# Last layer norm regrouped, head products in one multiplication a tile, more filler matmuls at TensorE's waits

**Trace summary.** One profiled execution on the slowest core, in us unless ns is written; L12 is line 12 of the kernel. 1 busy time (PEld: TensorE's weight loads), 2 busy tenths in 40 slices (PEclk: granted clock), 3 DMA queues, 4 the chain that ended last, 5 costly groups with the idle time before them and its releaser, 6 DMA issues.

```text
span 419.6 us, 9151 instructions
## 1 busy us (share of the span) xinstructions
PE 407.9 (97%) x3611; PEld 330.9 (79%) x3611; DVE 325.7 (78%) x608; ACT 239.7 (57%) x463; POOL 175.0 (42%) x106
## 2 busy tenths in 40 slices
PE   8999999999999999999999999999799999999997
PEld 7787767676678787776666766677699999999997
DVE  5589688888876888768997776557559899998883
ACT  5776464445545545454455766526477947767650
POOL 1566008888575666348887698206000000000000
PEclk9999999999999999999999999999989999999999
DMA  6962000000000000010003000797004626650000
GB/s 209 278 189 62 0 2 2 2 2 0 2 2 2 1 2 2 2 51 2 2 2 102 2 2 2 278 377 243 2 0 150 209 72 215 215 211 1 2 2 25
DMA packets 19737, 30.63 MB, mean 73 GB/s; under 512 B 2480, under 2 KB 16048, under 8 KB 19696
## 3 DMA queue, kind: packets, MB, share of 16 engines
q1 hardware_dynamic: 19616, 29.79, 21.3%
q0 software_dynamic: 80, 0.26, 0.2%
HBM read 29.79 MB, written 0.26 MB: 72 GB/s over the span
## 4 chain that ended last, share of the span: by engine, by line
PE 90%; DVE 4%; ACT 2%; POOL 1%; issue 1%; DVEq 0%; POOLq 0%
PE bank L1463 15%; PE bank L1448 12%; PE bank L1353 11%; PE bank L1330 7%; PE bank L1701 6%; PE bank L1702 6%; PE bank L1706 6%; PE bank L1363 4%; PE bank L1723 3%; PE bank L1724 3%; PE bank L1726 3%; PE bank L1557 2%; PE bank L1338 2%; ACT v L710 1%; PE bank L1280 1%
## 5 line engine op out<-in xcount | busy, mean ns | idle before, releaser
L963 DVE TENSOR_REDUCE mx<-bank 128x1 f32<-128x512 f32 (+1 forms) x144 | 87.5, 658 | 17.5 <-PE bank L1363 17.2
L1019 DVE TENSOR_TENSOR ering<-bank,mb 128x512 f32<-128x512 f32 (+1 forms) x128 | 79.4, 664 | 20.6 <-PE bank L1448 15.9
L761 ACT ACTIVATE ering<-ering 128x512 f32<-128x512 f32 (+1 forms) x128 | 74.3, 614 | 22.4 <-DVE ering L1019 22.3
L627 POOL TENSOR_TENSOR esum<-esum,ering 128x1024 f32<-128x1024 f32 (+1 forms) x32 | 74.4, 2325 | 15.4 <-ACT ering L761 12.8
L627 POOL TENSOR_TENSOR esum_odd<-esum_odd,ering 128x1024 f32<-128x1024 f32 (+1 forms) x26 | 61.1, 2350 | 24.2 <-ACT ering L761 22.7
L1463 PE MATMUL bank<-ering,v 128*64 128x256 f32 (+1 forms) x560 | 69.1, 386 | 0.0
L1448 PE MATMUL bank<-qh,ks 64*128 64x256 f32 (+1 forms) x560 | 63.5, 287 | 0.9 <-DVE ering L1019 0.8
L716 ACT ACTIVATE ks<-bank 128x512 fp32r<-128x512 f32 (+1 forms) x36 | 20.8, 576 | 67.3 <-PE bank L1353 67.1
L1448 PEld LDWEIGHTS bank<-qh,ks 64*128 64x128 f32 (+1 forms) x560 | 48.3, 184 | 9.3 <-issue 7.9
L1463 PEld LDWEIGHTS bank<-ering,v 128*64 128x64 f32 (+1 forms) x560 | 36.9, 136 | 23.3 <-issue 5.7
L1701 PE MATMUL bank<-xh,gu_l 128*128 128x256 f32 x180 | 48.2, 289 | 0.0
(11 more groups left out here) (230 smaller groups left out, 812.3 us busy)
## 6 DMA issues: line engine op xcount, KB each, us to landing
wgu<-exp_wgu SPq DMA_DIRECT2D x8, 1408.0 KB, 6.8
wd<-exp_wd SPq DMA_DIRECT2D x8, 640.0 KB, 7.3
wdt_s<-wdT SPq DMA_DIRECT2D x2, 1024.0 KB, 7.2
wgu<-base_wgu SPq DMA_DIRECT2D x1, 1408.0 KB, 6.6
raw<-ctxT SPq DMA_DIRECT2D x4, 256.0 KB, 3.5
raw<-ctxT SPq DMA_DIRECT2D x2, 512.0 KB, 5.4
wdk<-wdT SPq DMA_DIRECT2D x1, 1024.0 KB, 5.2
wd<-exp_wd SPq DMA_DIRECT2D x16, 64.0 KB, 7.1
```

Of the source, the lines that this page charges most:

```text
L627: pool.tensor_tensor(acc_e, acc_e, ering[n % RING][0:r, :, part, :], ALU.add).then_inc(summed, 1)
L761: act.activation(e, e, ACT.Exp, scale=XD ** -0.5).then_inc(e_ready, 1)
L963: dve.tensor_reduce(mx[:, k, c:c + 1], bank_at["look", p, c, k][:, 0:keys_of(c)], AX_X, ALU.max).then_inc(pr_max, 1)
L1019: dve.tensor_tensor(ering[u % RING][0:r, h, 0:n, :], bank_at["scores", u, h][0:r, 0:n * T].rearrange("p (n t) -> p n t", n=n), top_of, ALU ...
```

**Starting point.**

- time, median of 3 runs: 420.61 us (420.53 to 420.78)
- profiled execution: 422.17 us, its span 419.6 us
- TensorE busy (weight loads beside it): 407.9 us, 97% (330.9 us)
- VectorE busy: 325.7 us, 78%
- ScalarE busy: 239.7 us, 57%
- GpSimd busy: 175.0 us, 42%
- mean granted TensorE clock: 0.995 of full
- the chain that ended last: PE 90%, DVE 4%, ACT 2%

**Computes.**

```
def _layernorm(x, axis=-1, eps=1e-05):
    m = jnp.mean(x, axis=axis, keepdims=True)
    v = jnp.var(x, axis=axis, keepdims=True)
    return (x - m) / jnp.sqrt(v + eps)
...
        y = jnp.einsum('bhqk,bhkd->bhqd', att, v)
        y = y.transpose(0, 2, 1, 3).reshape(b, t, c)
        return y @ Wc
...
        base_y = _swiglu_mlp(xt, base_wgu, base_wd, I)
        logits = xt @ gate_w
        ...
        for e in range(E):
            ye = _swiglu_mlp(xt, exp_wgu[e], exp_wd[e], I)
            out = out + cw[:, e:e + 1] * ye
...
    x = x + _L0_attn_ref(_layernorm(x, axis=-1), ...)
    x = x + _L0_ffn_ref(_layernorm(x, axis=-1), ...)
```

**Modification.** Each tile's head outputs are multiplied by the reciprocal sums in one instruction, not two, with the heads in another order, which the rows of Wc follow on the host. The last layer norm calls `layernorm`: statistics of both tiles, then both normalisations. The filler matmuls at TensorE's waits go to bank 2, which nothing reads at that time: 10 and 5 ahead of the two products by Wc (none before), 16 and 2 ahead of the two transposes (3 and 10 before), and 5 behind them, as before.

```
--- before.py
+++ after.py
@@ -307,7 +307,7 @@
             "x_in", "wdt_in", "up_in", "qw_in", "cw_in", "kw_in", "vw_in", "misc_in"))
         raw_in = [sem(f"raw_in{i}") for i in range(len(RAW))]
         ffn_in = [sem(f"ffn_in{i}") for i in range(NSLOT)]
-        wc_in, beside_ready = sem("wc_in"), sem("beside_ready")
+        wc_in = sem("wc_in")
         wout_in = sem("wout_in")
         out_done, tab_in, gsel_ready = sem("out_done"), sem("tab_in"), sem("gsel_ready")
         const_ready, bd_zero, bd_ready = sem("const_ready"), sem("bd_zero"), sem("bd_ready")
@@ -1123,12 +1123,10 @@
                 dve.wait_ge(y2_done, i + 1)
                 link(dve.transpose(yt[:, qt, :, :].rearrange("p b j -> p (b j)"), bank[YB[qt]][:, :]))
                 link(dve.reciprocal(rdy[:, qt, :], yt[:, qt, :, AD]))
-                heads = yt[:, qt, :, 0:AD].rearrange("p (a b k) d -> p b a k d", a=2, b=2)
-                sums = rdy[:, qt, :].rearrange("p (a b k j) -> p b a k j", a=2, b=2, j=1).broadcast_to([P, 2, 2, 4, AD])
-                beside = yc[:, qt, :, :].rearrange("p (a k) (b d) -> p b a k d", a=2, b=2)
-                dve.tensor_tensor(beside[:, 0], heads[:, 0], sums[:, 0], ALU.mult).then_inc(beside_ready, 1)
-                link(dve.tensor_tensor(beside[:, 1], heads[:, 1], sums[:, 1], ALU.mult))
-                dve.wait_ge(beside_ready, i + 1)
+                heads = yt[:, qt, :, 0:AD].rearrange("p (b k) d -> p b k d", b=2)
+                sums = rdy[:, qt, :].rearrange("p (b k j) -> p b k j", b=2, j=1).broadcast_to([P, 2, 8, AD])
+                beside = yc[:, qt, :, :].rearrange("p k (b d) -> p b k d", b=2)
+                link(dve.tensor_tensor(beside, heads, sums, ALU.mult))
                 dve.transpose(y2[:, qt, :, :].rearrange("p g q -> p (g q)"), yc[:, qt, :, :].rearrange("p b j -> p (b j)")).then_inc(y2_ready, 1)
 
             rotary(1)
@@ -1152,15 +1150,7 @@
             normalise_heads(0)
             normalise_heads(1)
 
-            for i, tt in enumerate(tile_order(2)):
-                dve.wait_ge(o2_done, i + 1)
-                link(dve.tensor_tensor(xs[:, tt, :], bank[O2[tt]][:, 0:C], xs[:, tt, :], ALU.add))
-                link(dve.bn_stats(st[:, tt, :], xs[:, tt, :]))
-                dve.bn_aggr(ag[:, tt, :], st[:, tt, :]).then_inc(ln_ready, 1)
-                dve.wait_ge(sd_ready, TT * 2 + i + 1)
-                link(dve.reciprocal(rs[:, tt:tt + 1], sd[:, tt:tt + 1]))
-                dve.tensor_scalar(xn[:, tt, :], xs[:, tt, :], ag[:, tt, 0:1], rs[:, tt:tt + 1],
-                                  ALU.subtract, ALU.mult).then_inc(xn_ready, 1)
+            layernorm(2, xs, xn, added=(bank[O2[0]], bank[O2[1]]), added_done=o2_done)
             for i in range(TT):
                 dve.wait_ge(xh_ready, (1, len(TURNED))[i])
                 dve.tensor_tensor(turned_part(xl, i, 0, CC), turned_bank(i, 0, CC), turned_part(xh, i, 0, CC).bitcast(F32),
@@ -1662,6 +1652,7 @@
             outputs2(2)
             pe.wait_ge(wc_in, 16)
             for i, tt in enumerate(tile_order(2)):
+                keep_busy(bank[2], (10, 5)[i])
                 pe.wait_ge(y2_ready, i + 1)
                 for g in range(AG // 2):
                     ins = mm(bank[O2[tt]][:, 0:C], y2[:, tt, g, :], wc[:, g, :], start=(g == 0), stop=(g == AG // 2 - 1))
@@ -1669,12 +1660,12 @@
 
 
             for i, tt in enumerate(tile_order(2)):
-                keep_busy(bank[1], (3, 10)[i])
+                keep_busy(bank[2], (16, 2)[i])
                 pe.wait_ge(xn_ready, TT * 2 + i + 1)
                 for ct in range(CC):
                     ins = pe.transpose(XT[i][:, ct * P:(ct + 1) * P], xn[:, tt, ct * P:(ct + 1) * P], ident[:, :])
                 ins.then_inc(xt_done, 1)
-            keep_busy(bank[1], 5)
+            keep_busy(bank[2], 5)
 
             def gate_up(e):
                 for i in range(ICH):
@@ -1765,7 +1756,7 @@
         "w_k": two_parts(g["L0_xattn_w_k"]), "w_v": two_parts(g["L0_xattn_w_v"]), "w_out": g["L0_xattn_w_out"], "b_out": g["L0_xattn_b_out"],
         "wdT0": heads_by_parity(g["L0_attn_Wq_down"]), "wdT1": heads_by_parity(g["L0_attn_Wk_down"]), "wdT2": g["L0_attn_Wv_down"].T,
         "up0": g["L0_attn_Wq_up_c"], "up1": g["L0_attn_Wq_up_e"], "up2": g["L0_attn_Wk_up_c"],
-        "up3": g["L0_attn_Wk_up_e"], "up4": g["L0_attn_Wv_up"], "w_c": g["L0_attn_Wc"].reshape(2, 2, 4, AD, C).transpose(2, 1, 3, 0, 4).reshape(P, AG // 2, C),
+        "up3": g["L0_attn_Wk_up_e"], "up4": g["L0_attn_Wv_up"], "w_c": g["L0_attn_Wc"].reshape(2, 2, 4, AD, C).transpose(2, 0, 3, 1, 4).reshape(P, AG // 2, C),
         "gate_w": g["L0_ffn_gate_w"], "base_wgu": g["L0_ffn_base_wgu"], "base_wd": g["L0_ffn_base_wd"],
         "exp_wgu": g["L0_ffn_exp_wgu"], "exp_wd": g["L0_ffn_exp_wd"],
         "rope": rope_tables(),
```

**Estimate beforehand.** VectorE was taken to bound the kernel around the change, from 297.5 to 305.4, and TensorE from 306 to the end. 0.5 + 1.7 − 0.1 = 2.1 us of gain gave 418.5 us, range 417.8 to 420.1.

**After the run.** About level: a run takes 0.32% less time than it did.

The changed kernel takes 419.89 us, the median of 18 executions (419.76 to 420.06). The kernel before takes 420.80 us beside it (18 executions, 420.53 to 422.32). The ratio of the two is 0.9968, 95% interval 0.9959 to 0.9976, or about 1.35 us. That is more than the 0.9 us between the medians, because the ratio goes by the means and the executions of before fall into two groups: 11 lie between 420.53 and 420.97 us (mean 420.74), 7 between 421.89 and 422.32 us (mean 422.09). The 18 executions of the changed kernel are all in one group. A profile shows one execution of many; the one of the kernel before (422.17 us) belongs to the upper group.

A forecast was written before the change was run, and what follows sets the result against it.

The forecast's parts named there:

- One multiplication of twice the size saves 0.06 us a tile: VectorE's two half multiplications, 0.48 us, become one of about 0.42: some 0.06 us a tile, 0.1 in all.
- The regrouped layer norm hides two round trips of 0.36 us and gives 0.3 us back at the second projection: Last layer norm: VectorE's idle waits for ScalarE's square root, 0.7 us, vanish; the second tile's projection wait returns 0.3 us.
- Fillers hardly delay real work: TensorE's gaps before the experts: fillers of at most 0.13 us each end about when the awaited tiles are ready.
- its case in which the clock still falls and only 0.5 us stays: The clock drop isn't caused by these gaps, or only moves: 420.1 us, no change; chance of same 0.13.
- The clock then stays full, which gives 1.7 us less 0.1 for a wait: First expert products at full clock take about 1.7 us less; waiting for the turned tile's subtracted low part costs 0.1.
- The strongest way to the other side: The 33 fillers end after their tiles, each set delaying the chain some 0.4 us, clock still falls: 421.6 us; slower 0.04.
- the chain's 0.5 us: Net gain of about 0.5 us on the VectorE chain, from the multiplications and the regrouped layer norm.

**Why the prediction was right in direction and its gain over twice too large.**

The forecast was 418.5 us, a gain of 2.1; measured were 419.89 us and a gain of 0.9 in the median. The time lies in the range given (417.8 to 420.1), at its upper end. The 18 timed executions of the kernel before form two groups, 11 at a mean of 420.74 us and 7 at 422.09 us; the median lies in the lower one. Further runs with their granted clock, sorted by it, show what each part does:

| kernel, executions at full clock | mean | of all |
|---|---|---|
| before | 420.78 us | 32 of 70 |
| new fillers alone | 420.72 us (one more at 422.74 left out) | 12 of 12 |
| layer norm regrouped alone | 420.94 us | 2 of 12 |
| both VectorE changes, old fillers | 420.83 us | 3 of 12 |
| both VectorE changes, two fillers for ten | 420.04 us | 5 of 12 |
| both VectorE changes, new fillers but ten kept | 420.80 us | 11 of 11 |
| the whole change | 419.89 us | 18 of 18 |

**The gain of the median comes from the shorter VectorE chain together with the cut of ten fillers to two.** Neither brings it without the other. With everything changed but the ten fillers kept ahead of the second transpose the kernel took 420.80 us, as before; with them cut to two it took 419.89. With the fillers changed and the chain as it was it took 420.72. In the traces the second transpose of TensorE moves from 7.90 us after VectorE's first block transpose to 7.16, which is 0.74 us of the 0.85 between the lower group of before (420.74) and the changed kernel. The last 0.1 us isn't assigned; the first block transpose itself starts anywhere from 297.28 to 297.65 us in the eight profiled executions.

**The other fillers keep the clock full.** Of 70 executions of the kernel before, 38 had a mean clock below full and 22 of them lost time by it (they took 421.62 to 423.77 us, most of them about 1.3 us more than the others). With the new fillers, in three kernels, all 41 executions had a full clock; with both VectorE changes and two fillers for ten, but none of the other new ones, only 5 of 12 had. The traces show the same size of the loss: from the first expert product to the end it takes about 111.9 us in the four profiled executions at full clock, and about 113.3 us in the three with a mean of 0.995. In the 18 executions behind the result 7 of before lie in the upper group, 1.35 us above the others, so this is worth 7/18 × 1.35 = 0.5 us on average and nothing in the median: 0.85 + 0.5 is the 1.35 us of the ratio. (Those 18 have no clock on record; their two groups match those that have.) Which of the added sets are needed for it was not tested.

Point by point:

- *One multiplication of twice the size saves 0.06 us a tile.* Right. It took 0.42 us, and the next instruction starts 0.46 us after its beginning instead of 0.52.
- *The regrouped layer norm hides two round trips of 0.36 us and gives 0.3 us back at the second projection, net 0.4 us.* Right in mechanism, too small in size. 0.23 us were given back, and the layer norm became 0.61 us shorter, from 4.02 us (301.33 to 305.35) to 3.41 (300.97 to 304.38); 0.12 us of that is more than 0.72 − 0.23 and isn't assigned. With the multiplications the chain gains 0.74 us, where 0.5 was forecast. The split between the two is read from the traces; no run had the two fillers with only one of the VectorE changes.
- *Fillers hardly delay real work.* Right for the new counts: both transposes of TensorE start 0.47 us after the start of their tile's normalisation, before and after. But this step judged only the fillers that were added. What mattered was a set that was taken away. With the old fillers put back, the second tile was ready at 304.59 us and the second transpose started at 305.47, behind the ten, which swallowed the whole gain of the chain. The forecast put the chain's gain down to VectorE alone, also in its case in which the clock still falls and only 0.5 us stays, and gave the cut no part in it.
- *The clock then stays full, which gives 1.7 us less 0.1 for a wait.* This is the step that failed. That the fillers keep the clock full is right, in every execution. In the two profiled executions the size is nearly right too, 1.43 us from the first expert product to the end. But it was counted in each execution, and the median of before never had the loss. The profiled execution of before took 422.17 us and the median of the three timed ones was 420.61, a difference of 1.56 us that was known before the forecast: the profile showed an execution of the upper group. Between profiled executions the gain is 422.17 − 419.76 = 2.41 us, near the forecast of 2.1; between medians it is 0.9.
- *The strongest way to the other side, the fillers end after their tiles and the clock still falls.* Didn't come. But a part of the change taken alone does end there: with the layer norm regrouped and the old fillers the kernel took 423.84 us. The ten fillers end behind the second tile there, TensorE waits 1.41 us ahead of the first transpose instead of 0.55, and 10 of 12 executions had a lower clock, to 0.987. That the longer wait brings the lower clock is not shown: two other kernels with the same wait of 1.41 us had 9 of 12 and 7 of 12.

That the time fell into the range is in part luck. The forecast rested mainly on the clock's 1.6 us, which gave the median nothing; the upper end of the range, 420.1 us, is the case in which the clock brings nothing. With the chain's 0.5 us alone, the 420.80 us measured beside it would have become 420.3, outside the range; the chain gained 0.3 us more than forecast.

In this case's traces the clock fell to 0.53 after a stretch in which TensorE was busy 4.81 of 7.80 us, but only in some executions of one and the same program; in the profiled execution with both VectorE changes and the old fillers TensorE was busy 4.58 of 7.80 us and the clock stayed at 1.00. The Trainium skill says of it, in "TensorE: Matmul & The Clock Gate", section "Part 1: The HAM clock gate", that the hardware's look at TensorE's activity is free-running and isn't reset by the start of a kernel, so the point of the transition varies between runs. By that rule the same gaps are met or missed by chance; the spread over 70 executions agrees with it, and no run here shows the mechanism itself.

**What to carry to other kernels.**

Compare the time of the profiled execution with the timed median before pricing a stretch in its trace: what the profile shows beyond the median, as 1.56 us here, may be a loss that the median doesn't have. Filler matmuls stand in TensorE's order like real ones, so when a change makes a tile ready earlier, the fillers ahead of it must be cut by as much: eight too many cost 0.9 us here. A change that shortens one engine's chain and leaves TensorE's gaps can turn a gain into a loss through the clock: regrouping the layer norm alone took the median from 420.8 to 423.84 us. Here fillers in all of TensorE's waits kept the clock full in 41 of 41 executions.

**What the runs showed that was not expected.**

- A lower clock doesn't always cost time: 16 of 70 executions of the kernel before had a mean clock of 0.995 or 0.996 and took 420.77 to 421.14 us, as those at full clock (420.58 to 421.05 us). The half clock presumably lies then where TensorE isn't waited for; no profile fell on such an execution, so that stays open.
- A part that shortens the chain made the median worse by itself: the regrouped layer norm with the old fillers took 423.84 us, 3 us over the kernel before, with no instruction added. Eight of its 12 executions had a clock of 0.992 or less; of the kernel before, 2 of 70 had.
- When the clock fell earlier, it also slowed the transposes: 0.74 of full between 302 and 306 us, and 0.69 us for the first pair of transposes instead of 0.44, in an execution of 422.69 us of the kernel with both VectorE changes and two fillers for ten.
